# Two-layer transformer block: operands read in place, waits moved, a shorter gate chain and spare TensorE products in the attention openings

## The edit

- First stage: the gate does not divide its exponentials by their sum and compare with 0.1, but compares ten times the exponential with the sum; the test for a sum of weights of zero is gone. The gate's chain has 10 linked steps where it had 12, and its pieces stand elsewhere among VectorE's products with the experts' weights (`weigh`).
- Attentions: in the opening, TensorE makes four products of constants (128x128 with 128x256, bf16) into bank 7 behind every part of the ring.
- Stage between: TensorE reads the attention's output in place for its projection, ScalarE's copy of it is gone, and the wait for the last sequence's division moves to TensorE. The clearing of the value buffer by GpSimd is waited for by ScalarE ahead of its use, no longer at the head of ScalarE's and VectorE's programs. The wait for the last stores to land leaves the stage's end; SyncE waits for them in the next attention, ahead of the first load of a group, and ScalarE ahead of its first exponential.
- Last stage: both of ScalarE's copies ahead of the output projections (L1796, L1797) are gone, TensorE reads in place, and the projections stand behind unit 1 where they stood behind unit 2.

```diff
-    LINKS = 12
+    LINKS = 10
...
                     link(dve.tensor_reduce(mx[:, 1, :], ge[:, :, :], AX_X, ALU.add))
-                    link(dve.reciprocal(mx[:, 2, :], mx[:, 1, :]))
-                    link(dve.tensor_tensor(ge[:, :, :], ge[:, :, :], bc(2), ALU.mult))
-                    link(dve.scalar_tensor_tensor(out=lg[:, :, :], in0=ge[:, :, :], scalar=0.1, in1=ge[:, :, :],
-                                                  op0=ALU.is_ge, op1=ALU.mult))
+
+                    link(dve.scalar_tensor_tensor(out=lg[:, :, :], in0=ge[:, :, :], scalar=10.0, in1=bc(1),
+                                                  op0=ALU.mult, op1=ALU.is_ge))
+                    link(dve.tensor_tensor(lg[:, :, :], lg[:, :, :], ge[:, :, :], ALU.mult))
                 elif piece == 1:
                     link(dve.tensor_reduce(mx[:, 3, :], lg[:, :, :], AX_X, ALU.add))
-                    link(dve.scalar_tensor_tensor(out=mx[:, 1, :], in0=mx[:, 3, :], scalar=0.0, in1=mx[:, 3, :],
-                                                  op0=ALU.is_equal, op1=ALU.add))
-                    link(dve.reciprocal(mx[:, 2, :], mx[:, 1, :]))
+
+                    link(dve.reciprocal(mx[:, 2, :], mx[:, 3, :]))
...
                 weigh(0, 1)
+                left(0)
                 if last:
                     collect(*last)
-                left(0)
                 weigh(2)
                 if nxt:
                     gate_logits(*nxt)
+                weigh(3)
+                if nxt:
+                    gate_weights(*nxt, 0)
+                weigh(4)
+                if nxt:
+                    gate_weights(*nxt, 1)
                 left(1)
-                weigh(3)
-                for piece in range(2):
-                    if nxt:
-                        gate_weights(*nxt, piece)
-                    weigh(4 + piece)
-                weigh(6, 7)
+                weigh(5, 6, 7)
...
                         sp.wait_ge(s_filled, turned)
+                        if first and g == 0:
+                            for stored in c.kept[layer]:
+                                sp.wait_ge(stored, 16 * (1 + NCH))
...
+            for stored in c.kept[layer]:
+                act.wait_ge(stored, 16 * (1 + NCH))
             group(0, 0, 0, False)
...
+            def spare_products():
+
+                for _ in range(4):
+                    pe.matmul(c.ps[:, OB, 0:2 * P], c.ident_bf[:, :], c.late_bf[:, :], start=True, stop=True)
+
             for u in first_uses():
                 for part in parts_of(u[3]):
                     ring_part(u, part)
+                spare_products()
...
-            def turned_outputs(i, s):
-                ch = 2 * i + s
-                act.wait_ge(done["pe_a"], at("pe_a", ch - 1, "WO"))
-                act.wait_ge(c.o_moved[0][1], MOVED * (1 + N // 2))
-                act.activation(aoT[:, :], c.ao_all[:, bass.ds(CH * ch, CH)], ACT.Copy).then_inc(done["act_a"], 1)
...
+                act.wait_ge(cleared, 1)
                 act.wait_ge(valued, 2 + TC * ch)
...
-            act.wait_ge(cleared, 2)
-            in_phases(act, ahead_all, behind, {5: lambda: act.wait_ge(c.divided[0], B)})
+            in_phases(act, ahead_all, behind)
...
-            dve.memset(state[:, 0, 0, :], 0.0).then_inc(cleared, 1)
-            dve.wait_ge(cleared, 2)
+            dve.memset(state[:, 0, 0, :], 0.0).then_inc(chain_b, 1)
+            dve.wait_ge(chain_b, 1)
...
-            for k in range(2):
-                sp.wait_ge(stored[k], 16 * (1 + NCH))
+
+            c.kept[1] = stored
...
-                pe.wait_ge(done["act_a"], at("act_a", ch, "AOT"))
-                each("pe_a", lambda j: pe.matmul(c.ps[:, 1, tile(j)], aoT[:, tile(j)], w_of(c, "a0_o"), start=True, stop=True))
+                pe.wait_ge(done["act_b"], at("act_b", ch - 1, "VHEAD"))
+                each("pe_a", lambda j: pe.matmul(c.ps[:, 1, tile(j)], c.ao_all[:, CH * ch:CH * (ch + 1)][:, tile(j)], w_of(c, "a0_o"), start=True, stop=True))
...
-            in_phases(pe, ahead_all, behind)
+
+            in_phases(pe, ahead_all, behind, {5: lambda: pe.wait_ge(c.divided[0], B)})
...
-    U_AO, U_OUT, U_XF, U_GATE = 0, 2, 6, 10
+    U_OUT, U_XF, U_GATE = 1, 6, 10
...
-            def inputs(i, s):
-                ch = 2 * i + s
-                act.wait_ge(done["pe_a"], at("pe_a", ch - 1, "RO"))
-                act.activation(aoT[:, :], c.ao_all[:, bass.ds(CH * ch, CH)], ACT.Copy).then_inc(done["act_a"], 1)
-                act.activation(yT[:, :], c.yT_all[:, bass.ds(CH * ch, CH)], ACT.Copy).then_inc(done["act_a"], 1)
...
-                pe.wait_ge(done["act_a"], at("act_a", ch, "YT"))
-                each(lambda j: pe.matmul(c.ps[:, 5, j * D:j * D + MW], aoT[:, tile(j)], w_of(c, "f1_o"), start=True, stop=True))
-                each(lambda j: pe.matmul(c.ps[:, 4, tile(j)], yT[:, tile(j)], w_of(c, "a1_o"), start=True, stop=True))
+                ao, y = (a[:, CH * ch:CH * (ch + 1)] for a in (c.ao_all, c.yT_all))
+                each(lambda j: pe.matmul(c.ps[:, 5, j * D:j * D + MW], ao[:, tile(j)], w_of(c, "f1_o"), start=True, stop=True))
+                each(lambda j: pe.matmul(c.ps[:, 4, tile(j)], y[:, tile(j)], w_of(c, "a1_o"), start=True, stop=True))
...
-            in_phases(pe, None, behind)
+
+            in_phases(pe, None, behind, {5: lambda: pe.wait_ge(c.divided[1], B)})
```

More of the change, by code:

```diff
@@ L311, in gate_weights @@
                 ch = 2 * i + s
-                link, links = linked(ch, 1 + 4 * piece)
+                link, links = linked(ch, 1 + 3 * piece)
                 part = lambda k: w9[:, :, 3 * E0 * k:3 * E0 * (k + 1)].rearrange("p t (m e) -> p t m e", e=E0)
@@ L1103, in stage_between @@
     stats, mv, var_eps, rstd, ms, r1 = c.p3_stats, c.p3_mv, c.p3_var_eps, c.p3_rstd, c.p3_ms, c.p3_r1
-    aoT, qhead, vtok = c.oT[:, 1, 0:CH], sb("qhead", [P, G, CH]), sb("vtok", [P, TC, D])
+    qhead, vtok = sb("qhead", [P, G, CH]), sb("vtok", [P, TC, D])
     vhead = c.vst[:, :, :, :].rearrange("p s n r -> p (s n r)").rearrange("p (u r) -> p u r", u=TC * NG)
@@ L1141, in _ @@
             pool.sem_inc(chain_a, 3)
-            for ahead in (*scored, masked, copied, chain_b):
+            for ahead in (*scored, masked, copied):
                 pool.sem_inc(ahead, 1)
@@ L1247, in behind @@
                 copy(1)
-                if nxt:
-                    turned_outputs(*nxt)
                 projected(1)
@@ L1722, in stage_last @@
     sem = lambda name: nc.alloc_semaphore("e_" + name)
-    aoT, x2, x2n, base, ms, r2, xfT = c.e_aoT, c.e_x2, c.e_x2n, c.e_base, c.e_ms, c.e_r2, c.e_xfT
+    x2, x2n, base, ms, r2, xfT = c.e_x2, c.e_x2n, c.e_base, c.e_ms, c.e_r2, c.e_xfT
     lg0, lg, ex, good, red = c.e_lg0, c.e_lg, c.e_ex, c.e_good, c.e_red
-    yT, junk = sb("yT", [P, CH]), sb("junk", [P, TC, D])
+    junk = sb("junk", [P, TC, D])
     cnt, cmp, sel = (sb(n, [P, TC, E1]) for n in ("cnt", "cmp", "sel"))
@@ L1746, in stage_last @@
     width = {n: hid[n].shape[1] if n in hid else 2 for n in first_of}
-    U_AO, U_OUT, U_XF, U_GATE = 0, 2, 6, 10
+    U_OUT, U_XF, U_GATE = 1, 6, 10
     done = Done(nc, "e_", {
-        "pe_a": ["WO", "RO", "T_XF", "GATE"], "act_a": ["AOT", "YT", "X2N", "XF", "EXP"],
+        "pe_a": ["WO", "RO", "T_XF", "GATE"], "act_a": ["X2N", "XF", "EXP"],
         "dve_a": ["X2", "BASE", "MS", "LG0", "LG", "WTS"], "pool_a": ["X2", "R2"]})
@@ L1825, in behind @@
                         act.activation(hid[dst][:, half, :], c.ps[:, u % RB, :], ACT.Gelu).then_inc(up_taken, 1)
-                    if nxt and u == U_AO:
-                        inputs(*nxt)
                     if nxt and u == U_XF - 1:
@@ L1833, in behind @@
                     exponentials(*nxt)
-            in_phases(act, None, behind, {5: lambda: act.wait_ge(c.divided[1], B)})
+            in_phases(act, None, behind)
         @block.vector
@@ L2055, in build @@
     c.o_moved = [[nc.alloc_semaphore(f"o_moved{layer}{slot}") for slot in range(2)] for layer in range(2)]
+    c.kept = [(), ()]
     c.later_loaded = nc.alloc_semaphore("later_weights_loaded")
@@ L2094, in build @@
         c.e_x2, c.e_x2n, c.e_base = (spare[:, CH * k:CH * (k + 1)].rearrange("p (t d) -> p t d", d=D) for k in range(3))
-        c.e_aoT = spare[:, 4 * CH:5 * CH]
         c.e_xfT = spare[:, 5 * CH:7 * CH].rearrange("p (s n) -> p s n", s=2)
```

## What the kernel has to compute

```python
x = L0_attn_x                                     # (4, 1024, 128) float32
xn = _layernorm(x)
x = x + _L0_attn_ref(xn, ...) + _L0_ffn_ref(xn, ...)
xn = _layernorm(x)
x = x + _L1_attn_ref(xn, ...) + _L1_ffn_ref(xn, ...)

def _L0_attn_ref(...):      # 16 heads of 8, causal softmax attention, then Wo and bo
def _L0_ffn_ref(...):       # 8 experts of 128x128, all computed
    gate_logits = softmax(x @ gate_w + gate_b)
    selected = gate_logits >= 0.1
    weights = gate_logits * selected
    wsum = sum(weights)
    weights = weights / where(wsum == 0, 1, wsum)
    out = sum over e of weights[:, e] * (x @ expert_w[e] + expert_b[e])
def _L1_attn_ref(...):      # retention: (q k^T * decay) v without softmax, a group norm, then W_o
def _L1_ffn_ref(...):       # rms norm, causal softmax attention with wo, rms norm, 4 experts of which 2 are weighted in
```

## Baseline

| | us |
|---|---|
| median of 3 runs | 1384.49 |
| lowest, highest | 1383.41, 1384.88 |
| the profiled execution | 1383.57 |
| its span | 1381.5 |
| TensorE busy in the span | 1268.5 (92%) |
| VectorE busy | 1100.4 (80%) |
| ScalarE busy | 910.4 (66%) |
| GpSimd busy | 334.3 (24%) |

### Its profile

One profiled execution on the slowest core, in us unless ns is written; L12 is line 12 of the kernel. 1 busy time (PEld: TensorE's weight loads), 2 busy tenths in 40 slices (PEclk: granted clock), 3 DMA queues, 4 the chain that ended last, 5 costly groups with the idle time before them and its releaser, 6 DMA issues. The chain is left out here.

```text
span 1381.5 us, 35583 instructions
## 1 busy us (share of the span) xinstructions
PE 1268.5 (92%) x11836; PEld 620.3 (45%) x11836; DVE 1100.4 (80%) x1974; ACT 910.4 (66%) x1944; POOL 334.3 (24%) x485
## 2 busy tenths in 40 slices
PE   3899699999999998999996799999999999999998
PEld 2677333333333332555553233333333333656556
DVE  6887899999999982788886999999999963555444
ACT  2232088888888886656553388888888886444542
POOL 2222122222222223344344022222223231000000
PEclk9999699999999999899998699999999999999999
DMA  5221132323332310112002123232324220000000
GB/s 180 81 68 47 60 107 67 110 68 91 99 113 82 110 46 19 34 54 69 23 24 77 54 68 110 67 112 81 110 68 123 61 57 7 25 8 15 8 8 16
DMA packets 60577, 90.73 MB, mean 66 GB/s; under 512 B 14736, under 2 KB 37456, under 8 KB 60368
## 3 DMA queue, kind: packets, MB, share of 16 engines
q1 hardware_dynamic: 60352, 88.95, 21.3%
q10 hardware_dynamic: 144, 0.79, 0.2%
HBM read 35.66 MB, written 15.73 MB: 37 GB/s over the span
## 5 line engine op out<-in xcount | busy, mean ns | idle before, releaser
L917 ACT ACTIVATE a_prob<-banks 128x512 f32<-128x512 f32 (+2 forms) x1152 | 541.0, 546 | 109.4 <-PE banks L1032 102.7
L953 DVE TENSOR_REDUCE a_mx<-banks 128x2 f32<-128x1024 f32 (+1 forms) x512 | 563.6, 1151 | 7.1 <-PE banks L1011 1.8
L1032 PE MATMUL banks<-qe,ke 64*128 64x512 bf16 (+3 forms) x1536 | 314.1, 330 | 10.4 <-ACT a_prob L917 8.8
L1048 PE MATMUL banks<-a_prob,vst 128*32 128x512 f32 (+3 forms) x3072 | 315.7, 497 | 0.9
L1011 PE MATMUL banks<-km,qm 64*128 64x512 bf16 (+3 forms) x1536 | 273.8, 342 | 32.5 <-DVE a_mx L953 16.4
L870 POOL TENSOR_SCALAR_AFFINE_SELECT a_prob<-a_prob 128x512 f32<-128x512 f32 x256 | 163.1, 637 | 576.3 <-ACT a_prob L917 547.7
L1032 PEld LDWEIGHTS banks<-qe,ke 64*128 64x128 bf16 x1536 | 99.8, 94 | 241.7 <-ACT a_prob L917 181.7
L1011 PEld LDWEIGHTS banks<-km,qm 64*128 64x128 bf16 x1536 | 82.9, 94 | 138.3 <-DVE a_mx L953 92.4
L950 DVE TENSOR_REDUCE a_mx<-banks 128x4 f32<-128x512 f32 (+1 forms) x128 | 119.7, 956 | 16.8 <-PE banks L1016 14.6
L1016 PE MATMUL banks<-ident_bf,late_bf 64*128 64x64 bf16 x2048 | 121.9, 194 | 0.0
L1016 PEld LDWEIGHTS banks<-ident_bf,late_bf 64*128 64x128 bf16 x2048 | 106.8, 98 | 30.0 <-issue 5.4
(11 more groups left out here) (263 smaller groups left out, 1439.4 us busy)
## 6 DMA issues: line engine op xcount, KB each, us to landing
qe<-qm SPq DMA_DIRECT2D x32, 512.0 KB, 3.0
ke<-km SPq DMA_DIRECT2D x32, 512.0 KB, 3.8
qm<-scratch_q SPq DMA_DIRECT2D x192, 64.0 KB, 2.3
km<-scratch_k SPq DMA_DIRECT2D x192, 64.0 KB, 2.3
scratch_q<-p_parts SPq DMA_DIRECT2D x16, 384.0 KB, 2.9
scratch_k<-p_parts SPq DMA_DIRECT2D x16, 384.0 KB, 2.9
ao_all<-oT SPq DMA_DIRECT2D x128, 32.0 KB
weights<-scratch_inverse SPq DMA_DIRECT2D x64, 64.0 KB, 2.2
```

What stands on the lines that cost most here:

```text
L917: act.activation(prob[:, k % SLOTS, e, 0:w], c.ps[:, XB + x % XN, 0:w], ACT.Exp, scale=DH ** -0.5).then_inc(x_taken, 1)
L953: dve.tensor_reduce(mx[:, s, :, pairs[0], cl], c.ps[:, bank:bank + 2, 0:w], AX_X, ALU.max).then_inc(s_taken, 1)
L1032: ins = pe.matmul(c.ps[:, XB + x % XN, first:first + w], ke[rows, s, at + P * j:at + P * (j + 1)], qe[rows, s, at + q0:at + q0 + w], start ...
L1048: ins = pe.matmul(c.ps[32 * hh:32 * hh + 32, OB, q0 - CH * half:q0 - CH * half + w], c.vst[:, s, G * j + hh, :], prob[:, k % SLOTS, hh, 0: ...
```

## Expected

TensorE was taken to bound first, middle and last stages, VectorE and TensorE both nearly full in the attentions, VectorE's maxima pacing their openings. Terms of 7, 4, 2, 2.5 and 1.5 us sum to 17: 1384.5 - 17 = 1367.5 us, range 1361 to 1376.

## Measured

Change in run time: -1.2%.

The changed kernel takes 1367.95 us, median of four executions from 1362.96 to 1373.09, where the kernel before takes 1383.95, median of four from 1383.11 to 1384.88: the ratio is 0.9884, 95% interval [0.9852, 0.9916]. The profiled execution is the shortest of the four; its span is 1361.2 us.

A forecast was written before the change was run, and what follows sets the result against it.

The forecast's parts named there:

- The last stage, forecast at 7 us: Last stage: TensorE stands 8.2 us in six chunks for ScalarE's copies ahead of the output projections; removing them gives 7 us.
- The first stage, forecast at 4 us: First stage: TensorE waits 9.4 us for VectorE's weighted inputs; two gate steps fewer and the new order give 4 us.
- The stage between, forecast at 4.5 us in two waits: Between the attentions: 2 us from the 2.32 us head wait, about 2.5 us from not awaiting store landing at its end.
- The openings, forecast at a gain of 1.5 us: Openings of both attentions: four spare products fit TensorE's 0.52 us idle per ring use, raise its clock; 1.5 us gained.
- The strongest way to a slower kernel: Openings: clock stays low, spare products lose 36 us over 26 uses against 15.5 gained, 1405 us; slower kernel given 0.04.

## Review

### Why the time was forecast and most of its terms were not

The main cause of the measured outcome is the first stage's gate and order, and the last stage's operands read in place. With these two alone the kernel took 1365.34 us against 1384.38, ratio 0.9862 [0.9845, 0.9878]; the whole change took 1367.95 against 1383.95, ratio 0.9884 [0.9852, 0.9916]. The rest of the change gave nothing that can be measured in sum. The forecast of 1367.5 us met the time by luck: the two stages, counted at 11 us, gave 16.0 alone and 17.5 with the rest, in the profiled executions, and that made up for the 6 us counted for the stage between and the openings.

**The last stage, forecast at 7 us: right, a little small.** The reading was that TensorE stands 1.4 us in six chunks for ScalarE's copies, and that nothing else holds the projections. The stage went from 228.1 to 219.3 us, 8.8 less. The 8.2 us of waits vanished, and 2.0 us, in two chunks, came back as a wait for the normed input; TensorE's busy time fell by 1.9 us. What the projections' earlier place gave beside the copies was not measured apart.

**The first stage, forecast at 4 us: right in direction, half the size.** It went from 144.2 to 135.5 us, 8.7 less. The step that failed is the sizing: 4 us were taken from a wait of 9.4 us, as if what VectorE had to do per chunk stayed and only two steps of about 0.2 us went. But the profile held steps of another kind: a product of 32 elements that took 1,032 ns in the mean, and a second one of 474, where other products of the same size took 192. Of their 16 instances 13 ran beside an operation of GpSimd on two operands and ended with it; the three that did not took 0.19 us. With the old chain of 12 steps in the new order none met GpSimd, all took 0.19 us and the stage 139.4 us: the order gave 4.8 us, the shorter chain 3.9. The Trainium skill, page "SBUF — State Buffer", section "SBUF: two separate sides", has the rule: VectorE and GpSimd share a pair of ports under an exclusive lock, held for a whole instruction, and an operation of VectorE with two inputs in SBUF needs it against GpSimd's that reads SBUF. The trace agrees, with 1.15 us for the product beside GpSimd's 1.16.

**The stage between, forecast at 4.5 us in two waits: some 1.7 us at like clocks, and nothing to be seen in the kernel's time.** With this part alone the kernel took 1387.43 us against 1384.38, ratio 1.0004 [0.9982, 1.0026]. The waits did shrink, in the changed kernel from 2.32 to 1.35 us at the head and from 6.47 to 4.46 at the end. At the head VectorE, now free to start, ran into GpSimd's clearing: its two operations took 2.51 us where they took 0.88, and TensorE began 0.10 us behind them, so that 1 us went, not 2. The step that failed is to take a shorter wait for a shorter stage, and it failed twice.

First, the edit made the middle of the stage 1.3 us longer in all five kernels that have it. With its extra wait moved to TensorE, ScalarE's chunks run in a loop where they stood one by one, and the traces show six table loads on ScalarE, 1.28 us each, where there was one; beside two of them TensorE waits for ScalarE, and four products of scores take 1.82 us where they took 1.13. That the loop is the reason is argued from the traces and was not run by itself.

Second, TensorE is busy for nearly the whole stage, and its granted clock falls to half (1.2 of 2.4 GHz) in some executions behind the short waits at the head and near the end (0.78 us). With the same code and the same wait of 1.35 us at the head, the first 15 us held 94 matmuls at clock 1.00 in one execution and 49 at 0.67 in another. So the stage took 201.7 to 209.1 us with the new code and 207.3 to 209.9 with the old, and the 8.1 us that the changed kernel's profiled execution seemed to gain are mostly its clock. Why the clock falls in one execution and not in another stays open; with the old wait put back it fell for a shorter time than in two kernels without it. The four executions of the changed kernel fit this: spans of 1361.2, 1365.4, 1367.1 and 1371.4 us at mean clocks of 0.994, 0.992, 0.990 and 0.986, though in which stage the clock fell in the last three is not on record. The three kernels whose stage between is as before scatter over 1.2, 3.8 and 5.4 us, the five with the new one over 3.5 to 12.7, in 4 to 13 executions each.

**The openings, forecast at a gain of 1.5 us: the wrong sign.** The reading of the trace was that TensorE is idle 0.52 us in each use of the ring, so that spare products fit, and that a full clock pays at the first scores. The clock did come up, and three scores took 0.60 us in place of 1.03. But the spare products alone made the kernel slower, 1387.78 us against 1384.05, ratio 1.003 [1.0019, 1.0041]. The failed step is what sets the opening's length: not TensorE's share of a use at its long pieces, but the order of its work. Spare products stand behind every use, also behind the short pieces, where VectorE's maximum takes 0.69 us and TensorE is then the slower one, and ahead of the first scores. In the second opening TensorE comes from an idle time at half clock, four spare products take 1.04 us there, and VectorE waits up to 1.05 us for the next piece. The first scores came 27.4 and 30.5 us behind the opening's start; without the spare products, at half clock, 26.3 and 26.6. Over the profiled executions of eight kernels, four with spare products and four without, the first opening was at least 1.1 us longer with them and the second at least 3.3, and what came behind the first scores was not clearly shorter: 371.1 to 372.6 us of the first attention with them, 371.3 to 374.4 without. The page "TensorE: Matmul & The Clock Gate" of the Trainium skill says under "What's actually happening" that "the default state is throttled, and activity releases the throttle"; the trace agrees, with a clock of 0.50 through the second opening before and of 1.00 from 740 to 750 us with spare products. By that rule they do what they are for; here the clock did not set the openings' length. The 5 us from 780 on, in which TensorE was read as the limit at half clock, lie behind the second opening's first scores, at 778.3 us.

**The strongest way to a slower kernel, that the clock stays low under the spare products and 26 uses in two openings lose 36 us:** it did not happen. The clock was up within some 5 us of the second opening, and though it fell again there, it was for a short time (0.66 from 760 to 765 us and from 770 to 775). But its direction, a ring slowed by spare products, was the true one, with 3.7 us.

By the ratios, each times 1384 us, the parts alone add up to -19.1 (first and last stage), +0.6 (the stage between) and +4.2 (the spare products), -14.3 us, beside -16.1 for the whole, within the whole's interval of -20.5 to -11.6.

### What to carry to other kernels

Look for an operation that takes several times as long as its neighbours of the same size, and see what runs beside it: in this kernel a new order, in which two such products no longer met GpSimd's two-operand work, gave 4.8 us, more than taking steps out of their chain. An engine's copy that only moves an operand to a fixed place costs what its reader waits for it; where the loop is unrolled, read it in place. When a wait moves from one engine's program to another's, look in the trace for what else changed there: here it cost five more table loads on ScalarE and 1.3 us. Keep a clock up with spare work only where that engine is the limit of the stretch, and count such work at the low clock first; judge a change by several executions when its parts touch a place where the clock falls by chance, and compare stages at like clocks.

### What the runs showed of the hardware

- VectorE's product of 32 elements per partition with two operands in SBUF took up to 1.15 us instead of 0.19 beside GpSimd's operation on two operands of 1.16 us, in 13 of 13 meetings, and 0.19 in every instance that met none; two operations of VectorE that took 0.88 us took 2.51 beside GpSimd's memset of 1.95 us.
- TensorE's clock can fall behind an idle time of 1.35 us or hold over the same one: clock 0.67, 0.68, 0.89 and 1.00 in the first 15 us of the stage between, in four executions whose idle time there was equal. With 2.24 us it was 0.89 in one, with 2.32 us 0.64, 0.65 and 0.89 in three more.
- A table load of ScalarE took 1.28 us, and the number of them in the stage between went from one to six with an edit that takes a copy off ScalarE and adds no operation to it.
- In the changed kernel's four executions, 0.008 of the mean clock went with 10.2 us of span.
